# A joint pipelined stage: the second branch runs one step closer, and a gate, bias and residual become one VectorE operation

### Which function is being tuned?

```python
h = layernorm(x) * (1 + ca) + sa
x1 = x + ga * attn(h)              # linear half: softmax(q), softmax(k), v, small 8x8 products
h = layernorm(x1) * (1 + cb) + sb
h = h @ W_exp + b_exp              # butterfly half: 128 -> 512
h = butterfly(h, up_weights); h = gelu(h + up_bias)
h = butterfly(h, down_weights)
y = h @ W_con + b_con              # 512 -> 128
x2 = x1 + gb * (y + down_bias)
```

### What was edited?

The lags become 3 and 2, so the joint stage has 12 steps instead of 13. The butterfly's last VectorE work, (y + bias) * gate and then + x1 in a second operation, becomes one: y * gate + YD, where ScalarE has made YD = x1 + bias * gate from a new small table `bgate`. In the orders of the engines, TensorE's sums of the linear half (parts 2 and 3 of group n-2) now stand ahead of the butterfly's first matmuls, VectorE's linear residual stands ahead of the first half of the products, and ScalarE's output copy stands ahead of the exponentials.

```diff
+        bgate = sb("bgate", B)
...
+                    dve.wait_ge(s.bcol, 1)
+                    dve.tensor_scalar(bgate[:, :], gcol[:, 1, 1, :], bcol[:, 4:5], None, ALU.mult).then_inc(s.bcol, 1)
...
-        UP_LAG, IN_LAG = 4, 3
+        UP_LAG, IN_LAG = 3, 2
...
-            stages = ((0, down_weights, "mid"), (UP_LAG + 1, turn_out), (UP_LAG, up), (2, summed(2)), (2, summed(3)),
+            stages = ((0, down_weights, "mid"), (UP_LAG + 1, turn_out), (2, summed(2)), (2, summed(3)), (UP_LAG, up),
...
+            def gated(m, par):
+                if m == 0:
+                    act.wait_ge(s.bcol, 2)
+                    act.wait_ge(s.bd_y, STAGES)
+                act.wait_ge(s.c_x3, m + 1)
+                within(act, s.d_x4, 0, m)
+                act.activation(YD, X1[:, m * BANK:(m + 1) * BANK], ACT.Identity, bias=bgate[:, m // 2:m // 2 + 1]).then_inc(s.d_y, 1)
...
-            stages = ((0, down_weights, "early"), (1, values, "early"), (1, exponentials, "early"), (UP_LAG + 1, outputs), (UP_LAG, gelus), (0, lambda m, p: act_center(act, lpos(m)), "early"),
-                      (0, scaled, "mid"), (IN_LAG, lambda m, p: act_center(act, bpos(m))), (IN_LAG, scaled_x1))
+            stages = ((0, down_weights, "early"), (1, values, "early"), (UP_LAG + 1, outputs), (1, exponentials, "early"), (UP_LAG, gelus), (0, lambda m, p: act_center(act, lpos(m)), "early"),
+                      (0, scaled, "mid"), (UP_LAG, gated), (IN_LAG, lambda m, p: act_center(act, bpos(m))), (IN_LAG, scaled_x1))
...
             def gated(m, par):
-                if m == 0:
-                    dve.wait_ge(s.bcol, 1)
-                    dve.wait_ge(s.bd_y, STAGES)
                 within(dve, s.d_dn, 0, m + 1)
-                within(dve, s.d_x4, 0, m)
-                dve.tensor_scalar(YD, PS[:, 3, :], bcol[:, 4:5], gcol[:, 1, 1, m // 2:m // 2 + 1], ALU.add, ALU.mult).then_inc(s.d_y, 1)
                 within(dve, s.d_y, 0, m + 1)
                 within(dve, s.d_ot, 0, m - 1)
-                dve.tensor_tensor(XF[:, par, :], YD, X1[:, cols(m * BANK, BANK)], ALU.add).then_inc(s.d_x4, 1)
-
-            stages = ((1, maxima, "early"), (0, lambda m, p: dve_stats(dve, lpos(m), 0, p), "early"), (1, sums, "early"), (1, products(0), "early"), (2, residual, "early"),
+                dve.scalar_tensor_tensor(XF[:, par, :], PS[:, 3, :], gcol[:, 1, 1, m // 2:m // 2 + 1], YD, ALU.mult, ALU.add).then_inc(s.d_x4, 1)
+
+            stages = ((1, maxima, "early"), (0, lambda m, p: dve_stats(dve, lpos(m), 0, p), "early"), (1, sums, "early"), (2, residual, "early"), (1, products(0), "early"),
                       (IN_LAG, lambda m, p: dve_stats(dve, bpos(m), 0, p)), (1, products(1), "early"), (UP_LAG, gated))
```

More of the change, by code:

```diff
@@ L1411, in outputs @@
                 act.activation(OB[:, par, :, :], PS[:, 3, :].rearrange("p (i d) -> p i d", i=4), ACT.Copy).then_inc(s.d_o, 1)
-            return gelus, scaled, outputs
+            def gated(m, par):
[5 more added lines that the diff above has]
+                act.activation(YD, X1[:, m * BANK:(m + 1) * BANK], ACT.Identity, bias=bgate[:, m // 2:m // 2 + 1]).then_inc(s.d_y, 1)
+            return gelus, scaled, outputs, gated
         def act_joint(act):
             scaled, exponentials, values, down_weights = act_linear(act)
-            gelus, scaled_x1, outputs = act_butterfly(act)
-            stages = ((0, down_weights, "early"), (1, values, "early"), (1, exponentials, "early"), (UP_LAG + 1, outputs), (UP_LAG, gelus), (0, lambda m, p: act_center(act, lpos(m)), "early"),
-                      (0, scaled, "mid"), (IN_LAG, lambda m, p: act_center(act, bpos(m))), (IN_LAG, scaled_x1))
+            gelus, scaled_x1, outputs, gated = act_butterfly(act)
+            stages = ((0, down_weights, "early"), (1, values, "early"), (UP_LAG + 1, outputs), (1, exponentials, "early"), (UP_LAG, gelus), (0, lambda m, p: act_center(act, lpos(m)), "early"),
+                      (0, scaled, "mid"), (UP_LAG, gated), (IN_LAG, lambda m, p: act_center(act, bpos(m))), (IN_LAG, scaled_x1))
             return Pipeline(act, GROUPS, stages, GROUPS + UP_LAG + 1, 0, 2)
```

### What does the profiler show before the change?

The page is one execution under the profiler, slowest core; times in us unless marked ns, Lnnn a source line. Parts: engine busy times, 40 slices in busy tenths (PEclk is TensorE's granted clock), DMA queues, the critical chain, the costliest instruction groups (busy, mean ns, idle before and its releaser), DMA issues.

```text
span 1049.8 us, 22519 instructions
## 1 busy us (share of the span) xinstructions
PE 920.4 (88%) x7813; PEld 620.3 (59%) x7813; DVE 760.8 (72%) x1567; ACT 600.3 (57%) x1363; POOL 557.8 (53%) x372
## 2 busy tenths in 40 slices
PE   4864799999999988997999999999979976788786
PEld 3752477777777764443677777777744435556442
DVE  6956577887778853655778888888646759999961
ACT  4525677777777752333777777777642332355633
POOL 0310555555555553884555555555545747877740
PEclk9995999999999997998999999999988997899999
DMA  7101211111111111122111111111110200000001
GB/s 221 35 1 30 64 41 41 39 38 38 38 38 38 35 32 64 59 70 61 40 44 44 40 39 39 39 39 38 31 50 23 74 6 0 1 11 11 21 11 30
DMA packets 39318, 42.33 MB, mean 40 GB/s; under 512 B 12051, under 2 KB 27358, under 8 KB 38878
## 3 DMA queue, kind: packets, MB, share of 16 engines
q1 hardware_dynamic: 36988, 41.36, 14.6%
q10 hardware_dynamic: 2274, 0.26, 0.2%
HBM read 18.27 MB, written 2.10 MB: 19 GB/s over the span
## 4 chain that ended last, share of the span: by engine, by line
PE 65%; DVE 17%; issue 8%; POOL 5%; ACT 3%; DMA 1%; ACTq 0%; DVEq 0%; POOLq 0%; SPq 0%
PE PS L836 6%; PE PS L783 6%; PE PS L815 6%; PE PS L788 5%; PE PS L797 5%; PE PS L850 5%; PE PS L823 5%; PE PS L784 5%; PE PS L1046 4%; PE PS L1047 4%; PE PS L1056 3%; PE PS L844 3%; DVE arena L1256 2%; DVE PS L1457 2%; POOL arena L970 2%
## 5 line engine op out<-in xcount | busy, mean ns | idle before, releaser
L970 POOL TENSOR_TENSOR arena<-arena,ropes 128x1024 f32<-128x1024 f32 x64 | 152.3, 2380 | 275.9 <-DVE arena L949 268.4
L976 POOL TENSOR_TENSOR arena<-arena 128x1024 f32<-128x1024 f32 x64 | 151.0, 2359 | 5.0
L922 DVE TENSOR_REDUCE floor<-arena 128x16 f32<-128x1024 f32 x64 | 78.1, 1220 | 85.6 <-ACT arena L878 85.6
L897 ACT ACTIVATE arena<-PS,mxs 128x128 f32<-128x128 f32 x512 | 138.6, 390 | 0.4 <-DVE mxs L960 0.4
L878 ACT ACTIVATE arena<-PS 128x1024 f32<-128x1024 f32 x64 | 65.9, 1030 | 81.1 <-PE PS L784 81.1
L1086 ACT ACTIVATE arena<-PS,b1c 128x512 f32<-128x512 f32 (+1 forms) x48 | 32.8, 686 | 99.9 <-PE PS L1047 99.9
L850 PEld LDWEIGHTS PS<-arena,wo 128*128 128x128 f32 x512 | 70.1, 200 | 33.0 <-issue 28.7
L960 DVE TENSOR_REDUCE mxs<-PS 128x8 f32<-128x1024 f32 x64 | 78.4, 1224 | 15.5 <-PE PS L815 11.7
L949 DVE TENSOR_TENSOR arena<-arena,ropes 128x1024 f32<-128x1024 f32 x64 | 78.4, 1226 | 11.4 <-DVE arena L940 10.7
L1021 POOL TENSOR_TENSOR rsg<-mvg,mhalf 128x4 f32<-128x4 f32 x32 | 32.4, 1014 | 98.2 <-DVE mvg L1017 97.9
L783 PE MATMUL PS<-wqkv,arena 128*128 128x512 f32 x128 | 73.6, 658 | 12.0 <-DVE arena L940 11.9
(11 more groups left out here) (216 smaller groups left out, 1952.9 us busy)
## 6 DMA issues: line engine op xcount, KB each, us to landing
arena<-arena SPq DMA_DIRECT2D x128, 130.0 KB, 2.3
arena<-in_L_ffn_up_weights SPq DMA_DIRECT2D x9, 512.0 KB, 3.7
arena<-in_L_ffn_down_weights SPq DMA_DIRECT2D x9, 512.0 KB, 3.7
arena<-XA SPq DMA_DIRECT2D x128, 32.0 KB, 1.9
arena<-in_L_attn_x SPq DMA_DIRECT2D x2, 1024.0 KB, 6.6
out_x<-arena SPq DMA_DIRECT2D x8, 256.0 KB, 2.3
wqkv<-in_L_ffn_wqkv SPq DMA_DIRECT2D x2, 768.0 KB, 4.6
ropec<-in_rope SPq DMA_DIRECT2D x1, 1024.0 KB, 7.5
```

What stands on the lines that cost most here:

```text
L897: x = act.activation(EX[:, par % 2, k, :], PS[:, 4 + k // PAIRS, (k % PAIRS) * P:(k % PAIRS + 1) * P], ACT.Exp, bias=mxs[:, k:k + 1])
L970: pool.tensor_tensor(QS, QN[:, par % 2], tab, ALU.mult).then_inc(s.qk_s, 1)
L976: pool.tensor_tensor(QR.rearrange(halves, x=2), QC.rearrange(halves, x=2), QS.rearrange(halves, x=2)[:, :, ::-1, :], ALU.add).then_inc(s.q ...
```

### What were the times without the change?

| | before |
|---|---|
| median of 3 runs | 1049.57 us (1046.8 to 1055.57) |
| profiled execution | 1051.59 us, span 1049.8 us |
| busy over the span | PE 920.4, DVE 760.8, ACT 600.3, POOL 557.8 us |
| DVE busy from 890 to 1010 us | 28.70, 28.92, 28.95 and 27.98 of each 30 us |
| PE, ACT, POOL busy from 920 to 950 us | 25.46, 14.10, 22.85 of 30 us |
| POOL product of the joint stage (L1514), one of four in a step | 2211 ns |

### What happened to the run time?

New time over old: 0.9937, so faster.

| | before | after |
|---|---|---|
| median of 18 runs | 1051.24 us (1044.78 to 1058.05) | 1045.3 us (1038.78 to 1050.38) |
| ratio to before, 95% interval | | 0.9937 (0.9918 to 0.9956) |
| profiled execution, its span | 1051.59 us, 1049.8 us | 1045.72 us, 1043.9 us |
| DVE busy over the span | 760.8 us | 751.3 us |
| joint stage, first maxima to last product of VectorE | 860.43 to 1007.17: 146.74 us | 857.94 to 1013.57: 155.63 us |

The change made the kernel faster by 0.6%, half of the 1.2% forecast. The two parts of the joint stage moved in opposite directions: the last steps are 12.3 us shorter, and the stretch with VectorE's work is 8.9 us longer, although VectorE has less to do in it. (What lies ahead of the stage ended 2.5 us earlier in the profile of after.

A forecast was written before the change was run, and what follows sets the result against it. The prediction took VectorE to bound the joint stage until about 1010 us, then a chain through TensorE, ScalarE and VectorE. Its terms, 5.5 - 2.3 + 9.3 = 12.5 us saved, gave 1037 us, range 1026 to 1047.

The forecast's parts named there:

- The fused operation costs 0.66 us instead of 2.79, and VectorE loses 2.1 us of work per full step: Butterfly's gating on VectorE: one operation replaces two, up to 2.1 us per full step that gates, up to 10.6 together.
- Five full steps give some 1.1 us each: Joint stage before 1010 us: five gating steps each shorten by 1.1 us after VectorE's possible waits, 5.5 us in all.
- The tighter step delays the turn of x1 by 1.5 us, and VectorE waits there: Full steps: sums ahead of the butterfly's matmuls delay matmuls, GELUs, centring and x1's turn some 1.5 us; VectorE may wait.
- The forecast's way to a slower kernel: VectorE waits 3 us or more for x1's turn in eight steps, about 24 us back, about 1055 us; slower 0.05.
- Two early steps get 2.3 us of extra work: Joint stage: one earlier step also holds a butterfly layernorm (1.64 us), one a gate (0.66), giving back 2.3 us.
- A short last step goes, 9.3 us: Last steps: one short step goes; two gates there lie 10.8 us apart, of which 9.3 us is counted as gain.
- The deduction for the late sums: Last steps: the last sums also delay x1's turn, so 9.3 us is counted where two gates lie 10.8 us apart.
- ScalarE's added operation costs nothing: ScalarE's new operation in the joint stage adds no time, as ScalarE is busy under half the time.

The follow-up runs named there:

- TensorE kept busy: Kernel before with only the fused gate and ScalarE's rows, plus two unused matmuls per full step in TensorE's idle time: 1041.7 us, ratio 0.9924.

### Why was the prediction wrong?

The forecast was 1037 us, 1.2% faster: 5.5 us from the full steps, 2.3 us back for the work that two early steps get, and 9.3 us from one short step less at the end. Measured was 0.6%, 1045.3 us against 1051.24. That the time lies inside the stated range of 1026 to 1047 us is luck in part: the full steps went the other way, and the end of the pipeline gave more than was counted.

**The main cause.** The gain comes from the closer lag, which removes one of the short last steps; the fused gate by itself brings none that is clear of the noise. With the old lags put back and all else of the change kept, the kernel took 1050.63 us (ratio 1.0016), and the time behind the last products rose from 30.33 to 41.06 us. With the fused gate alone, old lags and orders, it took 1050.03 us (0.9996, 0.9959 to 1.0034). The gate itself did get 2.1 us shorter, but the step did not follow, since TensorE and ScalarE then set it, with TensorE at half clock in a part of it. The proof is the run that added two unused matmuls to each full step of the kernel with the fused gate alone: the granted clock rose from 0.92 to 1.00, the steps fell from 20.4 to 19.4 us, and the time from 1050.03 to 1041.7 us, by work added. In the changed kernel the steps are longer still: 21.1 us from one scaling of x1 to the next where TensorE's clock fell in between, and 19.8 where it did not, against 20.03 before.

**Step by step.**

- *The fused operation costs 0.66 us instead of 2.79, and VectorE loses 2.1 us of work per full step.* Right as to the operation: 0.66 us from start to start. VectorE's busy time in a step fell by less, from 19.3 to 17.8 us, since the layernorm's small addition waited for GpSimd in place of the gate (up to 0.90 us for 0.24).
- *Five full steps give some 1.1 us each.* This step failed, in sign. VectorE starts a step with the maxima of the softmax. From the fourth of them (in the kernel before, the start of the first step with a gate) to its last product the profile went from 97.15 us (910.02 to 1007.17) to 102.32 us (911.25 to 1013.57). The forecast took VectorE's busy share of 96% for the only bound and asked only where VectorE might wait a little. But before the change TensorE's and ScalarE's loop was close behind. In the kernel before, the exponentials waited 0.67 us for VectorE in a step; that, and no more, was the room, and with the fused gate alone and TensorE kept at full clock the step fell by just 0.65 us, to 19.38. With the new orders another loop is as long: ScalarE's output copy, table load and exponentials, VectorE's sums, residual and products, GpSimd's products and x1's layernorm, 19.81 us with TensorE at full clock.
- *The tighter step delays the turn of x1 by 1.5 us, and VectorE waits there.* Half right. TensorE's chain did become late, but VectorE waited 0.8 us in all for x1's turn, and 10.3 us for the exponentials, which stand on ScalarE behind the scaling of x1, an output copy and a table load. These were not in the forecast. The forecast's way to a slower kernel, 3 us or more of waiting for x1's turn in each of eight steps, did not come.
- *TensorE's clock* was not in the sum at all. The rows of before have it at 1.00 in the three full steps from 930.39 to 990.48; after, it is 0.91 or 0.92 in four of five. There, with one wait of 1.59 us and one of 2.17 us before it, the second layer's matmuls took 4.61 us. A step later, behind the same two waits, they took 3.60 at full clock, so the waits alone do not say when the clock falls.
- *Two early steps get 2.3 us of extra work.* Under-sized: they went from 16.28 and 17.50 us to 18.53 and 18.97, 3.7 us. In the first, the layernorm's small addition waited for GpSimd and the layernorm took 2.29 us for 1.64; in the second, VectorE waited 0.63 us for the turns of x and x1.
- *A short last step goes, 9.3 us.* Right, and slightly under-sized: 10.7 us between the kernels with old and new lags, 12.3 between before and after. The deduction for the late sums was not needed. Whether their new order helps there is not shown: with the fused gate and the old lags the rest took 41.06 us with the new orders (clock 0.94), and with the old ones 44.26 (0.86) and, with TensorE kept busy, 40.16 (0.97).
- *ScalarE's added operation costs nothing.* Right: it takes 0.71 us and ends 5.1 us before ScalarE's next work is ready.

The sum that came, by the profiles of the joint stage: 3.7 us and 5.2 us lost in the steps, 12.3 us gained at the end, 3.4 us in all; the medians have 5.9 us. The two profiled executions differ by 5.9 us as well, but 2.5 of these lie ahead of the joint stage, where single executions differ.

**The Trainium skill beside it.** The page "TensorE: Matmul & The Clock Gate", section "Part 1: The HAM clock gate (the "warmup" mystery)", says that the throttled clock is the default and that activity releases it. The trace agrees: 0.53 of full clock behind a wait of 2.35 us, 1.00 once that wait is filled with unused matmuls. (A wait of 2.35 us in a later step of the same execution was followed by full clock, so the length of the wait alone does not settle it.)

**What stays open.** The changed kernel's step stops at 19.8 us with TensorE at full clock. The rows close the loop named above, but no run shortened it alone. With an exponential in place of the GELU, and so without ScalarE's table loads, the wait for the exponentials is gone (1.1 us left of 10.3), and steps of 20.61 us remain at a clock of 0.92, in which VectorE's small addition of the layernorm waits for GpSimd and x1's turn for TensorE. Table loads and idle filling were not taken together. How much of the 5.7 us that the new orders cost in the steps is due to ScalarE's order, VectorE's and TensorE's was not tried apart, since undoing TensorE's order alone made a new wait of 36.1 us for the sums (1071.03 us). The closer lag was not run with the old gate, so what the fused gate gives beside it is not known, nor was the kernel before run with the unused matmuls.

### What carries over to other kernels?

Before an engine's work is cut, ask for the second longest loop of the step: a short wait of another engine for the one that is cut (here 0.67 us) is all that the cut can give as long as that loop stays as it is. A closer lag is worth the length of one draining step (10.7 us here), less what the steps ahead of it pay (3.2 us here). And look at the granted clock after each change that moves TensorE's waits: cutting another engine's work can gather its idle time into one longer piece and its clock can fall behind it, and unused matmuls in that piece can be faster than none.

### What did the runs show of the hardware that was not expected?

- **Added matmuls made a kernel faster.** Two unused matmuls (1.88 us together) in each full step took 1050.03 us to 1041.7 us, with the granted clock of these steps at 1.00 instead of 0.92. In the kernel before, pauses of 1.86 and 1.59 us left it at 1.00 in three steps, and in the step after them one of 1.87 us was followed by half clock (four matmul rows took 3.41 us for 1.98). With the fused gate alone, pauses of 2.34 to 2.69 us were followed by half clock in three steps and by full clock in a fourth.
- **A wait for GpSimd that moves to another instruction.** In the kernel before, the addition of two tiles in SBUF took 2.02 us beside GpSimd's products and 0.69 us without them. With that addition gone, VectorE's addition on 4 elements of each partition in x1's layernorm (0.24 us in the full steps before) took 0.53 to 0.90 us in the changed kernel, 1.21 us with the fused gate alone and 2.03 us without table loads, ending with GpSimd's product; where GpSimd was between products it took 0.17 us. The Trainium skill, page "GPSIMD Engine Reference", section "1. Specifications", says that GpSimd shares its SBUF interfaces with VectorE, with contention for VectorE instructions in a two-port mode or with two inputs in SBUF. The trace agrees as to the addition of two tiles, and the operation with one input in PSUM took 0.74 us beside the same products.
- **Table loads.** Each took 1.28 us. The Trainium skill, page "ScalarE: Activation LUTs", section "What ACT_TABLE_LOAD costs", gives 1283 ns for the load itself; the trace agrees.
